# Recurrent gate and linear attention on one core: hidden matmuls in a new bank order with their waits split up, and DVE's maximum over the scores ahead of a sum of squares

## The chip, the cores and the metric

The kernel runs on one core of a Trainium2 chip. The time is device microseconds of one execution. The engines work side by side, each on a queue of its own that is taken in order, and semaphores tie them together: TensorE (PE), VectorE (DVE), ScalarE (ACT), GpSimd (POOL) and the queue that issues transfers (SP).

## The reference

From one input x (4 sequences of 512 tokens, 128 wide, layer-normalised first) two branches are computed, and their product is added to x:

```
xn = layernorm(x)
s  = linear attention(xn): 64 heads of 64, relu(q) (relu(k)^T v) per token over heads, / (q . sum k + eps), @ Wo + bo
for l in range(2):                     # the gate branch
    h = shift_token(x); q, k, v = split(h @ wqkv)          # 8 heads of 64
    q, k = l2norm(q) * q_scale, l2norm(k) * k_scale; rotary
    o = softmax(8 q k^T over this and the last window of 64 keys) @ v
    x = x + o @ wo
    h = layernorm(shift_token(x)) * ln_g + ln_b
    a, g = split(h @ w1 + b1)                               # 341 hidden columns each
    x = x + (a * gelu(g)) @ w2 + b2
out = x0 + s * silu(x)
```

## The kernel before

The gate branch comes first and the linear branch after it. The change touches the gate branch alone.

The gate branch cuts its attention into 32 tiles (2 layers, 2 pairs of sequences, 8 windows of 64 tokens; a tile has the window of both sequences of a pair on its 128 partitions). Each engine has a hand-written list for a loop over steps `for s in STEPS`, s from -3 to 38. Step s carries three tiles in different stages: scores and softmax of tile s + 1, output of tile s, projection of tile s + 3 (`LEAD` is 3), whose norms are made one step later, as "tile s + 2". Beside that, each run of four steps (`UT`) carries the feed-forward part of a unit of four tiles, spread over the turns s % 4: turn 0 the attention's output projection `wo` (L1024) and, on ACT, the gelu of an earlier unit; turn 1 the centring and the hidden product `a`; turn 2 the variance and the product with w2 (L1024 too, both go through `shifted`); turn 3 the hidden product `g`.

The lists of one step, in order, with the lines of the profile:

- PE: transposes of q and k of tile s + 1 (L952); a unit's matmul (centre L1049, variance L1055, spread L1061, or first half of wo L1024); scores of s + 1 (L965, L972); transposes of the probabilities of s (L985); projection of s + 3 (L927); product with the values of s (L1011); values of s + 1 (L939); then a wait for `second_kept` and `ot_ready` of tile s; then the unit's large matmuls (hidden L1068, or L1024).
- DVE: copy of the turned k (L694); a small unit operation (L762, L766 or L770); sum of squares of tile s + 2 (L745, `sum_squares`); maximum over the scores of s + 1 (L712, `find_max`); copy of the first half of the turned probabilities (L689); work on the weights of the linear branch (peaks L793 in steps 5 to 16, L798 in four of them, low parts L833 in steps 18 on, none in turn 0); rotary cosine part of s + 3 (L725); copy of the attention's output of s (L707, `ot_ready`); twice a reciprocal (L750) and a half of the sine part (L736); the unit's large operation (residual L758, gates L776 or L784).
- ACT: copy of the turned q (L515); weights or gelu; seed of the inverse norm of tile s + 2 (L547, L549, two small activations that wait for POOL's floor); copy of the second half of the turned probabilities (L510); eight exponentials of s + 1 (L539); values (L530); square of the projection of s + 3 (L522); in turn 1 a square (L553), in turn 2 the diagonal (L558).
- POOL: floor on the norms of tile s + 2 (L439, waits for the sum of squares); the negated maximum times the inverse norm of s + 1 (L424, waits for the maximum); four small refining steps and the product with k (L398 to L404, L451); scaling of the probabilities (L433); sum of the rotary parts (L444).

POOL's and ACT's lists, on which the prediction leans, read so in the code (middle lines of one step):

```
if is_tile(s + LEAD - 1):            # POOL
    floor_norms(s + LEAD - 1)
if is_tile(s + 1):
    negate_max(s + 1)
...
if is_tile(s + LEAD - 1):            # ACT
    seed(rn[:, n % 4, :], norm_x[:, n % 2, :], ...)
if is_tile(s):
    keep_second(s)
if is_tile(s + 1):
    exponentials(s + 1, 0)
```

PSUM has eight banks of 512 columns: 0 and 1 hold the projection, 2 and 3 the turned q and k and then the scores, 4 and 5 the turned probabilities (4 the values too), 6 (`O_BANK`) the attention's output and one sum, 7 (`F_BANK`) the unit's small results and the other sum. The three hidden matmuls of 128, 128 and 85 rows use three of them by `H_BANKS`. The next step's unit work and scores are held back until DVE has read the hidden results (`outputs_free`).

Of the kernel before, what the change touches and what calls it, by code (L numbers as in the profile page):

```python
# [46 lines left out]
TILES = DEPTH * PAIRS * BLOCKS  # L47
UT = 4
FFN_UNITS = TILES // UT
FC = UT * WIN  # L50
LEAD = 3
EDGE = SEQ + 2
HID_TILES = [(f * P, min(P, HID - f * P)) for f in range(-(-HID // P))]
NF = len(HID_TILES)
# [95 lines left out]
def gate_branch(nc, keep, weights, x, lin_w, lin_wo):  # L150
# [3 lines left out]
    with ExitStack() as ctx:  # L154
# [51 lines left out]
        p_turned, first_kept, second_kept = sem("p_turned"), sem("first_kept"), sem("second_kept")  # L206
# [62 lines left out]
            return lin_parts[:, (2 * j + part) * SPLIT:(2 * j + part + 1) * SPLIT]  # L269

        QK_BANK, S_BANK, PT_BANK, V_BANK, O_BANK, F_BANK = 0, 2, 4, 4, 6, 7
        H_BANKS = (F_BANK, O_BANK, PT_BANK + 1)
        SUMS = (O_BANK, F_BANK)
        CONSTS = 26
        NEWTON = 4
# [2 lines left out]
        def is_tile(n):  # L278
            return 0 <= n < TILES
# [340 lines left out]
        def _(dve):  # L620
# [89 lines left out]
            def find_max(n):  # L710
                dve.wait_ge(sim_ready, n + 1)
                nc.vector.tensor_reduce(smax[:, :].rearrange("p (r i) -> p r i", r=2),  # L712
                                        psum[:, S_BANK:S_BANK + 2, :].rearrange("p r (i k) -> p r i k", k=2 * WIN),
                                        AX_X, ALU.max, negate=True).then_inc(smax_ready, 1)
# [122 lines left out]
            for s in STEPS:  # L837
                if is_tile(s + 1):
                    keep_turned_k(s + 1)
                if unit_of(s, "centre") is not None:  # L840
                    keep_centred(unit_of(s, "centre"))
                if unit_of(s, "var") is not None:
                    keep_variance(unit_of(s, "var"))
                if unit_of(s, "g") is not None:
                    divide_by_deviation(unit_of(s, "g"))
                if is_tile(s + LEAD - 1):
                    sum_squares(s + LEAD - 1)
                if s == -LEAD + 1:
                    variance_of_input(1)
                if s == -LEAD + 2:  # L850
                    keep_normalised(1)
                if is_tile(s + 1):
                    find_max(s + 1)
                if is_tile(s):
                    keep_first(s)
                if s == TURN_STEP - 1:
                    scale_input(1)
                if s == TURN_STEP + 1:
                    keep_normalised(2)
                if s == TURN_STEP + 2:  # L860
                    keep_odd_input(3)
                    keep_normalised(3)
                if 0 <= s - PEAK_STEP < SPLITS:
                    find_peak(s - PEAK_STEP)
                if s in WO_PEAK_STEPS:
                    find_wo_peak(WO_PEAK_STEPS.index(s))
                if s == SCALE_STEP - 1:
                    top_of_partition()
                if s == SCALE_STEP:
                    choose_scales()  # L870
                if s in SPLIT_STEPS:
                    low_weights(SPLIT_STEPS.index(s))
                if is_tile(s + LEAD):
                    cosine_part(s + LEAD)
                if is_tile(s):
                    keep_outputs(s)
                if is_tile(s + 1):
                    inverse_sums(s + 1, 0)
                if is_tile(s + LEAD):
                    sine_part(s + LEAD, 0)  # L880
                if is_tile(s + 1):
                    inverse_sums(s + 1, 1)
                if is_tile(s + LEAD):
                    sine_part(s + LEAD, 1)
                if s == -LEAD:
                    keep_normalised(0)
                if s in PREP_STEP:
                    add_hidden_bias(PREP_STEP.index(s))
                if unit_of(s, "wo") is not None:
                    add_to_residual(unit_of(s, "wo"), wo_ready, mid_ready)  # L890
                if unit_of(s, "a") is not None:
                    apply_gates(unit_of(s, "a"))
                if unit_of(s, "w2") is not None:
                    add_to_residual(unit_of(s, "w2"), w2_ready, unit_done)
                if unit_of(s, "g") is not None:
                    keep_gates(unit_of(s, "g"))
# [7 lines left out]
        def _(pe):  # L904
# [97 lines left out]
            def times_values(n):  # L1002
                pe.wait_ge(first_kept, n + 1)
                pe.wait_ge(second_kept, n + 1)
                for b in range(2):
                    rows = both_parts(n, b)
                    for i in range(FH // 2):
                        for r in range(2):
                            head = 2 * i + r
                            first = (b * FH // 2 + i) * WIN  # L1010
                            last = nc.tensor.matmul(psum[r * HALF:(r + 1) * HALF, O_BANK, first:first + WIN],  # L1011
                                                    v_tok[rows, b, head * FD:(head + 1) * FD],
                                                    p_t[rows, r, i, b * WIN:(b + 1) * WIN], start=True, stop=True)
                    if b == 0 and where(n)[2] == 0:
                        last.then_inc(first_row, 1)
                        pe.wait_ge(first_row, n // BLOCKS + 1)
                last.then_inc(pv_ready, 1)
# [21 lines left out]
            def project_hidden(u):  # L1039
                pe.wait_ge(gated, nth(u, NF, NF - 1))  # L1040
                layer = unit_place(u)[0]
                rows = [P] * (NF - 1) + [HID_TILES[-1][1] + 1]
                for b in (1, 0):
                    last = shifted(u, w2[:, layer], lambda b, f: ffn[:, f, b, :], rows, b)
                last.then_inc(w2_ready, 1)

# [14 lines left out]
                nc.tensor.matmul(psum[:, F_BANK, :], ones_m[:, :], diag[:, :], start=True, stop=True) \  # L1061
                    .then_inc(spread_filled, 1)

            def hidden(u, part, filled):

                layer = unit_place(u)[0]
                for f, (f0, m) in enumerate(HID_TILES):
                    nc.tensor.matmul(psum[0:m, H_BANKS[f], :], w1[:, layer, part * HID + f0:part * HID + f0 + m],  # L1068
                                     h2n[:, :], start=True, stop=True).then_inc(filled, 1)

# [15 lines left out]
            for s in STEPS:  # L1086
                if is_tile(s + 1):
                    turn_qk(s + 1)
                outputs_free(s - 1)
                if unit_of(s, "wo") is not None:  # L1090
                    project_attention(unit_of(s, "wo"), 1)
                if unit_of(s, "centre") is not None:
                    centre(unit_of(s, "centre"))
                if unit_of(s, "var") is not None:
                    variance(unit_of(s, "var"))
                if unit_of(s, "g") is not None:
                    spread(unit_of(s, "g"))
                if is_tile(s + 1):
                    scores(s + 1)
                if is_tile(s):  # L1100
                    turn_probabilities(s)
                if is_tile(s + LEAD):
                    project_qk(s + LEAD)
                if is_tile(s):
                    times_values(s)
                if is_tile(s + 1):
                    project_v(s + 1)
                if is_tile(s):
                    pe.wait_ge(second_kept, s + 1)
                    pe.wait_ge(ot_ready, s + 1)  # L1110
                if s in (TURN_STEP, TURN_STEP + 1):
                    turn_input(2 + s - TURN_STEP)
                if s in PREP_STEP:
                    hidden_bias(PREP_STEP.index(s))
                if unit_of(s, "wo") is not None:
                    project_attention(unit_of(s, "wo"), 0)
                if unit_of(s, "a") is not None:
                    if unit_of(s, "centre") is not None:
                        pe.wait_ge(hc_kept, unit_of(s, "centre") + 1)
                    hidden(unit_of(s, "a"), 0, a_filled)  # L1120
                if unit_of(s, "w2") is not None:
                    if unit_of(s, "var") is not None:
                        pe.wait_ge(var_kept, unit_of(s, "var") + 1)
                    project_hidden(unit_of(s, "w2"))
                if unit_of(s, "g") is not None:
                    u = unit_of(s, "g")
                    pe.wait_ge(h2_ready, u + 1)
                    pe.wait_ge(w1_ready, unit_place(u)[0] + 1)
                    hidden(u, 1, g_filled)

            def turn_gate(c):
                for up in range(2):
# [530 lines left out]
```

## Time and profile before

| | |
|---|---|
| median of 3 runs | 900.35 us (900.14 to 902.1) |
| the profiled execution | 898.37 us, span 896.6 us |
| PE busy over the span | 90% |
| DVE busy | 73% |
| ACT busy | 60% |
| POOL busy | 44% |

The span of 40 slices of 22.4 us each, engines' busy share in tenths, and the clock that TensorE was granted, from the page of the profile:

```profile
PE   2688889999899999987889999999999999999976
DVE  6778779888888888754568485784857858487587
ACT  2566687776778787864642735536364463644635
PEclk9889999999999999999989999999999999999999
```

The gate branch takes the first 18 slices or so, the linear branch the rest. A line of the timeline gives start, duration, engine, line, operation, output and inputs with the number of instructions merged, and in brackets the time that the engine stood idle before it and what released it.

### The profile page before, as it was taken

How to read it: one execution, taken by the hardware profiler on the slowest of the kernel's cores; microseconds unless marked ns; L12 is line 12 of the kernel's file. 1: busy time of each engine (PE TensorE's matmuls, PEld its weight loads, DVE VectorE, ACT ScalarE, POOL GpSimd, SP SyncE). 2: the span in 40 equal slices, each digit the busy share in tenths (PEclk: the TensorE clock that was granted, in tenths of full speed). 3: DMA queues.
4: the chain of work that ended last, by engine and by line, in shares of the span. 5: the costliest groups of instructions: out<-in, count | busy, mean ns of one | idle time of the engine just before them, and what ended most of it. 6: DMA issues, size and time to landing. Idle time of an engine off the chain costs nothing.

```text
span 896.6 us, 37594 instructions
## 1 busy us (share of the span) xinstructions
PE 807.0 (90%) x16968; PEld 612.8 (68%) x16968; DVE 656.3 (73%) x1212; ACT 535.8 (60%) x1267; POOL 394.1 (44%) x480
## 2 busy tenths in 40 slices
PE   2688889999899999987889999999999999999976
PEld 1354545555555555553788989889898898988865
DVE  6778779888888888754568485784857858487587
ACT  2566687776778787864642735536364463644635
POOL 7665656555566666610044226062260712507110
PEclk9889999999999999999989999999999999999999
DMA  7007000000000000000610000000000000000000
GB/s 240 1 2 291 16 1 26 24 25 2 14 1 1 1 2 2 2 1 1 162 39 4 4 15 4 4 16 4 16 4 4 16 4 16 5 4 16 4 16 8
DMA packets 14512, 22.80 MB, mean 25 GB/s; under 512 B 3684, under 2 KB 11664, under 8 KB 13840
## 3 DMA queue, kind: packets, MB, share of 16 engines
q1 hardware_dynamic: 14352, 20.40, 7.3%
q8 instruction: 133, 2.18, 1.0%
q14 instruction: 27, 0.22, 0.1%
HBM read 19.34 MB, written 1.05 MB: 23 GB/s over the span
## 4 chain that ended last, share of the span: by engine, by line
PE 47%; DVE 2%; ACT 1%; issue 1%; DMA 1%; SPq 0%; ACTq 0%
PE psum L1535 20%; PE psum L1589 10%; PE psum L1544 9%; PE psum L1573 7%; DVE v_s L1441 1%; PE psum L1559 1%; ACT wo_sb L1378 1%; DMA o_s<-in_L_attn_Wo 1%; ACT o_s L1380 0%; DVE o_s L1466 0%; DVE recip L1455 0%; ACT denom L1363 0%; ACT q_s L1356 0%; SPq L1302 0%; ACT y_sb L1371 0%
## 5 line engine op out<-in xcount | busy, mean ns | idle before, releaser
L1535 PE MATMUL psum<-xn_t,lin_w 128*64 128x128 f16 x6144 | 191.5, 221 | 3.7 <-issue 3.3
L1535 PEld LDWEIGHTS psum<-xn_t,lin_w 128*64 128x64 f16 x6144 | 177.1, 111 | 17.8 <-issue 17.1
L1323 POOL TENSOR_TENSOR k_acc<-k_acc,v_s 128x1024 f32<-128x1024 f32 x49 | 115.9, 2364 | 43.8 <-ACT v_s L1350 38.6
L1391 ACT ACTIVATE lin_w<-o_s 128x256 f16<-128x256 f32 x256 | 89.6, 411 | 66.9 <-PE psum L1589 65.1
L1477 DVE TENSOR_TENSOR lin_w<-o_s,lin_w 128x256 f16<-128x256 f32 x256 | 93.0, 418 | 41.3 <-ACT lin_w L1391 41.3
L539 ACT ACTIVATE prob<-psum,negmax,rn 128x128 f32<-128x128 f32 x256 | 113.1, 465 | 4.3 <-POOL negmax L424 2.4
L1589 PE MATMUL psum<-wo_sb,lin_w 64*128 64x256 f16 (+1 forms) x2048 | 100.8, 246 | 3.1 <-DVE lin_w L1477 3.1
L1288 POOL TENSOR_TENSOR y_sb<-y_sb,y_low 128x256 f32<-128x256 f32 x7 | 5.1, 734 | 220.5 <-ACT y_low L1371 220.5
L1441 DVE TENSOR_TENSOR v_s<-psum,k_sum 128x1024 f32<-128x1024 f32 x64 | 78.4, 1224 | 18.3 <-PE psum L1535 17.5
L1466 DVE TENSOR_TENSOR o_s<-psum,recip 128x512 f32<-128x512 f32 x128 | 88.5, 691 | 4.4
L1544 PE MATMUL psum<-xn_t,lin_w 128*128 128x256 f16 x768 | 90.4, 276 | 1.0 <-PEq L154 1.0
L1589 PEld LDWEIGHTS psum<-wo_sb,lin_w 64*128 64x128 f16 x2048 | 76.1, 95 | 16.5 <-DVE lin_w L1477 3.2
L1350 ACT ACTIVATE v_s<-psum 128x1024 f32<-128x1024 f32 x49 | 50.2, 1024 | 60.3 <-PE psum L1544 60.3
L1356 ACT ACTIVATE q_s<-psum 128x1024 f32<-128x1024 f32 x64 | 65.4, 1022 | 31.2 <-PE psum L1535 31.2
L433 POOL TENSOR_TENSOR prob<-prob,rinv 128x512 f32<-128x512 f32 x64 | 65.6, 1040 | 38.7 <-DVE rinv L750 38.4
L1544 PEld LDWEIGHTS psum<-xn_t,lin_w 128*128 128x128 f16 x768 | 73.5, 99 | 11.9 <-issue 1.2
L1573 PE MATMUL psum<-v_s,q_s 64*64 64x65 f32 x4096 | 69.4, 220 | 8.7 <-DVE o_s L1466 4.4
L1573 PEld LDWEIGHTS psum<-v_s,q_s 64*64 64x64 f32 x4096 | 64.5, 134 | 15.7 <-DVE o_s L1466 5.5
L927 PE MATMUL psum<-wqkv_sb,res 128*64 128x512 f32 x256 | 66.4, 642 | 5.7 <-ACT qk_sq L522 3.8
L1068 PE MATMUL psum<-h2n,w_sb 128*128 128x512 f32 (+1 forms) x96 | 45.1, 605 | 17.2 <-issue 14.8
L539 ACT ACTIVATION_READ_ACCUMULATOR prob<-psum,negmax,rn 128x1 f32 x256 | 54.5, 213 | 0.0
L444 POOL TENSOR_TENSOR gate<-gate,qk_sin 128x1024 f32<-128x1024 f32 x22 | 51.9, 2359 | 3.0 <-DVE qk_sin L736 3.0
(165 smaller groups left out, 1342.6 us busy)
## 6 DMA issues: line engine op xcount, KB each, us to landing
o_s<-in_L_attn_Wo SPq DMA_DIRECT2D x16, 256.0 KB, 6.7
lin_w<-in_L_attn_Wq SPq DMA_DIRECT2D x1, 2048.0 KB, 7.7
lin_w<-in_L_attn_Wk SPq DMA_DIRECT2D x1, 2048.0 KB, 13.1
lin_w<-in_L_attn_Wv SPq DMA_DIRECT2D x1, 2048.0 KB, 17.5
lin_w<-in_L_attn_Wo SPq DMA_DIRECT2D x4, 512.0 KB, 3.3
wqkv_sb<-in_L_ffn_wqkv SPq DMA_DIRECT2D x2, 768.0 KB, 5.0
lin_w<-in_L_attn_x SPq DMA_DIRECT2D x2, 512.0 KB, 6.2
lin_w<-rotary SPq DMA_DIRECT2D x1, 1024.0 KB, 7.5
```

What stands on the lines that cost most here:

```text
L433: nc.gpsimd.tensor_tensor(prob[:, heads, :], prob[:, heads, :], rinv[:, heads].unsqueeze(2).broadcast_to([P, FH // 2, 2 * WIN]), ALU.mult) ...
L539: e = nc.scalar.activation(prob[:, h, :], psum[:, S_BANK + half, i * 2 * WIN:(i + 1) * 2 * WIN], ACT.Exp, bias=negmax[:, h:h + 1], scale=r ...
L927: last = nc.tensor.matmul(psum[b * HALF:(b + 1) * HALF, QK_BANK + a, :], res[:, 2 * pair + b, w * WIN:(w + 1) * WIN], wqkv[:, layer, a * I ...
L1323: nc.gpsimd.tensor_tensor(k_acc[:, :, :], k_acc[:, :, :], k_parts[n], ALU.add).then_inc(k_added, 1)
L1391: nc.scalar.activation(o_half(c, piece, HIGH), o_piece(piece), ACT.Copy).then_inc(o_high, 1)
L1441: nc.vector.tensor_tensor(v_s[:, :, g * GH:(g + 1) * GH], by_head("v", g).rearrange("p n s -> p s n"), k_sum[:, :].unsqueeze(2).broadcast_ ...
L1466: nc.vector.tensor_tensor(to, by_token(g)[:, :, :, 0:LD].rearrange("p h s j -> p j h s"), by, ALU.mult).then_inc(taken["out"], 1)
L1477: nc.vector.tensor_tensor(o_half(c, piece, LOW), o_piece(piece), o_half(c, piece, HIGH), ALU.subtract) \
L1535: last = nc.tensor.matmul(by_head(kind, g)[h * HALF:(h + 1) * HALF, n, :], weight(WEIGHT[kind], i, a), xn_t[:, b, t, h, :], start=(k == 0) ...
L1544: last = nc.tensor.matmul(by_pair(g)[:, n, :], weight(WEIGHT["k"], g * GH + 2 * n, a, heads=2), xn_t[:, b, t, :, :].rearrange("p h s -> p ...
L1573: last = nc.tensor.matmul(by_token(g)[u * HALF:(u + 1) * HALF, h, n, 0:LD + 1], q_s[rows, s, :], v_s[rows, s, 0:LD + 1], start=True, stop= ...
L1589: last = nc.tensor.matmul(psum[:, Y_BANK + u, 0:halves * DIM].rearrange("p (a n) -> p a n", n=DIM), o_half(c, piece, part)[rows, row * WT: ...
```

## The change

Three edits. `H_BANKS` becomes banks 7, 5, 6 in place of 7, 6, 5, so the last hidden matmul and not the second goes to the output's bank. PE's wait for `second_kept` and `ot_ready` behind the values of s + 1 is gone; in its place `times_values(n)` waits for the output copy of tile n - 1, the first half of wo and the last hidden matmul wait for that of tile s, and the product with w2 waits for it before its second sequence (bank 6) alone. On DVE, for s of 1 and more, the maximum over the scores of tile s + 1 stands ahead of the sum of squares of tile s + 2. POOL's and ACT's lists of the gate branch stay as they are.

```
-        H_BANKS = (F_BANK, O_BANK, PT_BANK + 1)
+        H_BANKS = (F_BANK, PT_BANK + 1, O_BANK)
...
-                if is_tile(s + LEAD - 1):
+                if is_tile(s + LEAD - 1) and s < 1:
                     sum_squares(s + LEAD - 1)
...
                 if is_tile(s + 1):
                     find_max(s + 1)
+                if is_tile(s + LEAD - 1) and s >= 1:
+                    sum_squares(s + LEAD - 1)
...
             def times_values(n):
                 pe.wait_ge(first_kept, n + 1)
                 pe.wait_ge(second_kept, n + 1)
+                if n:
+                    pe.wait_ge(ot_ready, n)
...
                 for b in (1, 0):
+                    if b == 0:
+                        pe.wait_ge(ot_ready, min(UT * (u + 2) + 3, TILES))
                     last = shifted(u, w2[:, layer], lambda b, f: ffn[:, f, b, :], rows, b)
...
                 for f, (f0, m) in enumerate(HID_TILES):
+                    if f == NF - 1:
+                        pe.wait_ge(ot_ready, tiles)
...
-                if is_tile(s):
-                    pe.wait_ge(second_kept, s + 1)
-                    pe.wait_ge(ot_ready, s + 1)
...
                 if unit_of(s, "wo") is not None:
+                    pe.wait_ge(ot_ready, min(s + 1, TILES))
                     project_attention(unit_of(s, "wo"), 0)
```

On DVE, in the middle of a step of turn 3 (L770 is the unit's small operation, L745 the sum of squares, L712 the maximum, L689 the first copy of the turned probabilities):

```order
 L694 COPY k_t<-psum 128x2x4x64 [waits qk_turned]
 L770 TENSOR_TENSOR h2n<-hc,psum 128x512 [waits spread_filled]
-L745 TENSOR_REDUCE norm_x<-qk_sq 128x16 [waits newton,sq_ready]
-L712 TENSOR_REDUCE smax<-psum 128x8 [waits sim_ready]
+L712 TENSOR_REDUCE smax<-psum 128x8 [waits sim_ready]
+L745 TENSOR_REDUCE norm_x<-qk_sq 128x16 [waits newton,sq_ready]
 L689 COPY p_t<-psum 128x512 [waits p_turned]
```

The reduction that waits for the scores (`sim_ready`) now comes first, and the one whose input is there a step earlier stands behind it.

On PE, at the end of a step of turn 3, before (L1011 product with the values, L939 values of the next tile, L1068 hidden, L952 next step's transposes):

```order
L1011 MATMUL psum<-p_t,v_tok 64x64 [waits second_kept,first_kept]
L1011 MATMUL psum<-p_t,v_tok 64x64 x15
L939 MATMUL psum<-wqkv_sb,res 64x512 [waits first_kept]
L939 MATMUL psum<-wqkv_sb,res 64x512
L1068 MATMUL psum<-h2n,w_sb 128x512 [waits h2_ready,w1_ready,ot_ready,second_kept]
L1068 MATMUL psum<-h2n,w_sb 128x512
L1068 MATMUL psum<-h2n,w_sb 85x512
L952 MATMUL psum<-ident,gate 128x128 [waits exp_ready,rot_ready]
```

And the same place with the change (the added lines shift the numbers, L1076 is the hidden matmul):

```order
L1015 MATMUL psum<-p_t,v_tok 64x64 [waits ot_ready,second_kept,first_kept]
L1015 MATMUL psum<-p_t,v_tok 64x64 x15
L941 MATMUL psum<-wqkv_sb,res 64x512 [waits first_kept]
L941 MATMUL psum<-wqkv_sb,res 64x512
L1076 MATMUL psum<-h2n,w_sb 128x512 [waits w1_ready,h2_ready]
L1076 MATMUL psum<-h2n,w_sb 128x512
L1076 MATMUL psum<-h2n,w_sb 85x512 [waits ot_ready]
L954 MATMUL psum<-ident,gate 128x128 [waits exp_ready,rot_ready]
```

The wait for the output copy moved from the first hidden matmul to the third; the order of the matmuls is unchanged.

## Rows read from the trace of the kernel before

**Rows 1.** The page's first part: busy time of each engine.

```profile
PE 807.0 (90%) x16968; PEld 612.8 (68%) x16968; DVE 656.3 (73%) x1212; ACT 535.8 (60%) x1267; POOL 394.1 (44%) x480
```

**Rows 2.** Timeline of PE: probability transposes, steps 4, 20 to 24, 28.

```profile
88.42 1.09 PE L985 MATMUL psum<-ident,prob 128*128 128x128 f32 x8
...
274.59 1.09 PE L985 MATMUL psum<-ident,prob 128*128 128x128 f32 x8
...
284.62 1.09 PE L985 MATMUL psum<-ident,prob 128*128 128x128 f32 x8
...
295.94 1.09 PE L985 MATMUL psum<-ident,prob 128*128 128x128 f32 x8
...
307.42 1.09 PE L985 MATMUL psum<-ident,prob 128*128 128x128 f32 x8
...
319.68 1.09 PE L985 MATMUL psum<-ident,prob 128*128 128x128 f32 x8
...
365.01 1.09 PE L985 MATMUL psum<-ident,prob 128*128 128x128 f32 x8
```

**Rows 3.** Waits by line, 90 to 400 us: engine, line, releaser, us, times, longest.

```profile
PE psum L1068 <- issue: 14.8, 12, 2.5
```

**Rows 4.** Timeline of DVE, gates of step 21, then steps 23 and 24.

```profile
291.30 2.40 DVE L784 SCALAR_TENSOR_TENSOR ffn<-psum,b_sb,g_act 128x512 f32<-128x512 f32 x3
...
306.92 1.21 DVE L745 TENSOR_REDUCE norm_x<-qk_sq 128x16 f32<-128x1024 f32 x1
308.05 1.21 DVE L712 TENSOR_REDUCE smax<-psum 128x8 f32<-128x1024 f32 x1
309.18 0.68 DVE L689 COPY p_t<-psum 128x512 f32<-128x512 f32 x1
...
312.75 0.16 DVE L750 RECIPROCAL rinv<-rsum 128x4 f32<-128x4 f32 x1
...
314.07 2.46 DVE L776 TENSOR_SCALAR g_act<-psum,b_sb 128x512 f32<-128x512 f32 x3
...
319.83 1.23 DVE L712 TENSOR_REDUCE smax<-psum 128x8 f32<-128x1024 f32 x1 [1.36 <-PE psum L972]
...
325.86 0.18 DVE L750 RECIPROCAL rinv<-rsum 128x4 f32<-128x4 f32 x1 [0.46 <-ACT prob L539]
```

**Rows 5.** Timeline of POOL, step 23: the floor on the norms.

```profile
308.22 0.24 POOL L439 TENSOR_SCALAR norm_x<-norm_x 128x16 f32<-128x16 f32 x1 [2.83 <-DVE norm_x L745]
```

**Rows 6.** Timeline of ACT, steps 22 to 25.

```profile
303.76 1.27 ACT L558 ACTIVATE diag<-ident,rstd 128x128 f32<-128x128 f32 x4
...
308.49 0.22 ACT L547 ACTIVATE norm_ln<-norm_x 128x16 f32<-128x16 f32 x1 [1.94 <-POOL norm_x L439]
...
309.58 0.46 ACT L539 ACTIVATE prob<-psum,negmax,rn 128x128 f32<-128x128 f32 x1
...
321.36 0.21 ACT L547 ACTIVATE norm_ln<-norm_x 128x16 f32<-128x16 f32 x1
...
322.20 0.45 ACT L539 ACTIVATE prob<-psum,negmax,rn 128x128 f32<-128x128 f32 x1
...
327.86 0.60 ACT L515 ACTIVATE q_t<-psum 128x512 f32<-128x512 f32 x1
```

**Rows 7.** Timeline of ACT and DVE, step 2: copied q to maximum.

```profile
64.63 0.59 ACT L515 ACTIVATE q_t<-psum 128x512 f32<-128x512 f32 x1
...
66.63 1.22 DVE L712 TENSOR_REDUCE smax<-psum 128x8 f32<-128x1024 f32 x1 [0.65 <-PE psum L972]
```

**Rows 8.** Timeline of PE: unit matmuls ahead of the scores, steps 22, 23, 24.

```profile
293.75 1.05 PE L1055 MATMUL psum<-mean_col,hsq 128*128 128x1 f32 x8
...
305.18 1.10 PE L1061 MATMUL psum<-diag,ones_m 128*128 128x512 f32 x2 [0.39 <-ACT diag L558]
...
316.58 1.95 PE L1024 MATMUL psum<-o_t,fwo_sb 128*64 128x257 f32 x16
```

**Rows 9.** Timeline of PE, step 4: the same sixteen matmuls, behind a wait.

```profile
83.69 3.55 PE L1024 MATMUL psum<-o_t,fwo_sb 128*64 128x256 f32 x16
```

More of the change, by code:

```diff
@@ L271, in gate_branch @@
         QK_BANK, S_BANK, PT_BANK, V_BANK, O_BANK, F_BANK = 0, 2, 4, 4, 6, 7
-        H_BANKS = (F_BANK, O_BANK, PT_BANK + 1)
+        H_BANKS = (F_BANK, PT_BANK + 1, O_BANK)
         SUMS = (O_BANK, F_BANK)
@@ L845, in _ @@
                     divide_by_deviation(unit_of(s, "g"))
-                if is_tile(s + LEAD - 1):
+                if is_tile(s + LEAD - 1) and s < 1:
                     sum_squares(s + LEAD - 1)
@@ L853, in _ @@
                     find_max(s + 1)
+                if is_tile(s + LEAD - 1) and s >= 1:
+                    sum_squares(s + LEAD - 1)
                 if is_tile(s):
@@ L1004, in times_values @@
                 pe.wait_ge(second_kept, n + 1)
+                if n:
+                    pe.wait_ge(ot_ready, n)
                 for b in range(2):
@@ L1043, in project_hidden @@
                 for b in (1, 0):
+                    if b == 0:
+                        pe.wait_ge(ot_ready, min(UT * (u + 2) + 3, TILES))
                     last = shifted(u, w2[:, layer], lambda b, f: ffn[:, f, b, :], rows, b)
@@ L1062, in spread, with hidden @@
                     .then_inc(spread_filled, 1)
-            def hidden(u, part, filled):
+            def hidden(u, part, filled, tiles):
                 layer = unit_place(u)[0]
                 for f, (f0, m) in enumerate(HID_TILES):
+                    if f == NF - 1:
+                        pe.wait_ge(ot_ready, tiles)
                     nc.tensor.matmul(psum[0:m, H_BANKS[f], :], w1[:, layer, part * HID + f0:part * HID + f0 + m],
@@ L1107, in _ @@
                     project_v(s + 1)
-                if is_tile(s):
-                    pe.wait_ge(second_kept, s + 1)
-                    pe.wait_ge(ot_ready, s + 1)
                 if s in (TURN_STEP, TURN_STEP + 1):
@@ L1115, in _ @@
                 if unit_of(s, "wo") is not None:
+                    pe.wait_ge(ot_ready, min(s + 1, TILES))
                     project_attention(unit_of(s, "wo"), 0)
@@ L1119, in _ @@
                         pe.wait_ge(hc_kept, unit_of(s, "centre") + 1)
-                    hidden(unit_of(s, "a"), 0, a_filled)
+                    hidden(unit_of(s, "a"), 0, a_filled, min(s + 1, TILES))
                 if unit_of(s, "w2") is not None:
@@ L1128, in _ @@
                     pe.wait_ge(w1_ready, unit_place(u)[0] + 1)
-                    hidden(u, 1, g_filled)
+                    hidden(u, 1, g_filled, min(s + 1, TILES))
             def turn_gate(c):
```

## The prediction

> **What bounds the kernel now.** I read the page's busy shares first, then the timeline of PE over the gate branch, then the waits, and last DVE, ACT and POOL step by step. PE is busy for 90% of the span [rows 1]; the change lies in the gate branch alone, so the linear branch should keep its time. The transposes of the probabilities (L985) start as the scores end, once a step, and mark the steps: 274.59, 284.62, 295.94, 307.42 and 319.68 us [rows 2], so 10.03, 11.32, 11.48 and 12.26 us for steps 20 to 24, 45.09 us for one round of four turns. From step 4 to step 28 it is 365.01 - 88.42 = 276.59 us for 24 steps. Within a step PE stands still mostly ahead of the hidden matmuls: 14.8 us in 12 waits [rows 3], marked "issue" since the wait for the output copy stands alone in PE's queue. That is the wait that the change takes away. The reader should see that the other engines are not far behind PE: DVE runs from the sum of squares (306.92) through to the gates (314.07 and 2.46 more) without an idle bracket [rows 4].
>
> **The removed wait and the bank order.** With banks 7, 5, 6 two of three hidden matmuls run while DVE still copies the output. If PE alone set the pace, the 14.8 us [rows 3] would go, and 1 to 2 us of small waits ahead of w2, so at most about 16 us. The other end is nothing: PE reaches the next transposes sooner and then waits for the gates, the exponentials or the copied q. I take nothing, because the third edit slows those others beyond PE, as follows. The new wait in `times_values` is for a copy one step old; it holds nothing.
>
> The Trainium skill speaks for the gain: its page Perfetto Trace Analysis (Matmuls) says that independent groups of matmuls should rotate through PSUM banks, so that reading one out overlaps the next group. By that the sum would be 898.37 - 16; it is the first rival below.
>
> **The swapped reductions.** Before, the sum of squares filled the time in which PE computes the scores; its input is ready a step earlier. Now DVE stands before the maximum until the scores are there, and the sum of squares follows. In step 24 DVE waited 1.36 us for the scores even with the sum of squares ahead [rows 4]. The swap does not bring the exponentials forward either. POOL takes the floor of the norms, which needs the sum of squares (it waited 2.83 us for it in step 23 [rows 5]), ahead of the negated maximum; ACT takes the seed, which needs the floor, ahead of the exponentials. Both lists are unchanged, so the maximum gains nothing by coming first, and the exponentials now stand behind maximum plus sum of squares.
>
> I call F the start of the maximum in a step, just as the scores end, and work out the next F.
>
> - Maximum to exponentials: 1.13 us to the next DVE start (308.05 to 309.18), sum of squares 1.21, from its end (308.13) to ACT's seed 0.36 (308.49), from there to the first exponential 0.84 (321.36 to 322.20) [rows 4, 6]. Together F + 3.54. In step 23 it was 309.58 - 307.47 = 2.11 behind the scores' end.
> - ACT free for the next q: exponentials, values and square take 327.86 - 322.20 = 5.66 [rows 6]: F + 9.20. From the start of that copy to the next maximum at least 66.63 - 64.63 = 2.00 us [rows 7]. **Turn 0 takes 11.20 us** (ACT bound).
> - DVE: the second reciprocal waits for the exponentials, 325.86 - 322.20 = 3.66 behind their start [rows 4, 6]: F + 7.20, and with its half sine 0.66 (two such pairs are 314.07 - 312.75 = 1.32) DVE is free at F + 7.86. The chain before it is no later: 2.26 for both reductions and 312.75 - 309.18 = 3.57 for the rest is 5.83 to the first reciprocal.
> - **Turn 1**: gates 2.40, then the variance matmuls 0.05 later, and 295.94 - 293.75 = 2.19 to the next transposes, 0.15 more to the maximum (319.68 against 319.83) [rows 2, 4, 8]: 7.86 + 2.40 + 0.05 + 2.19 + 0.15 = 12.65.
> - **Turn 2**: the diagonal starts when ACT is free, the spread 305.18 - 303.76 = 1.42 later, then 307.42 - 305.18 = 2.24 and 0.15 [rows 2, 6, 8]: 9.20 + 3.81 = 13.01.
> - **Turn 3**: gates 2.46, then 0.05, then 319.68 - 316.58 = 3.10 and 0.15 [rows 2, 4, 8]: 7.86 + 5.76 = 13.62.
>
> A round is 50.48 us against 45.09, 5.4 more. PE is done with its hidden matmuls at about F + 8.1 in each, so the removed wait buys nothing.
>
> Six rounds from step 4 to 28 make 302.9. Four steps have a second peak reduction, which outlasts the exponentials' wait by about 0.4 each: 1.6. Step 17 has a chain of small operations for the scales, about 1. Step 5 has no gates yet: minus 0.4. That is 305.1 against 276.59: **28.5 us more**. Steps 1 to 3, 28 and 29 are swapped too; at 1.2 to 1.4 us each, as in a round, another **6.5 us**. Steps up to 0 and from 30 on have no swap. Sum 35 us on the profiled 898.37, which makes 933.4; the median of the runs shown lies 1.98 above the profiled one. I take 934 for the median.
>
> Bounds. Below: the operations behind the maximum may pack more tightly where ACT's idle time before was real cover. In ACT's terms a step's exponentials come 1.4 us later, and part of that fits before the copied q; I price that as the third rival, 920. Above: each wait of PE grows, and the clock may fall.
>
> **Clock.** PE's sixteen L1024 matmuls took 3.55 us in step 4 [rows 9] against 1.95 in step 24 [rows 8]: the level of 1.2 GHz in place of 2.4, 1.6 us for one group. With the same PE work spread over 50.5 us in place of 45.1, this may come more often. The Trainium skill's page TensorE: Matmul & The Clock Gate (HAM oscillation) says that pauses between groups of matmuls let the clock fall, and the next group starts slow. Here I expect pauses of 1.3 to 2.2 us split over a step. The clock is worth a rival, not a term of the sum.
>
> **The rivals.**
> - Faster: the swap is harmless, since the maximum is ready up to 1.1 us sooner where the sum of squares used to run past the scores, and PE still sets the pace. Then the gain is 14.8 plus the small waits: **884**. For it: PE's 90% and the waits of rows 3. Against it: the order of POOL and ACT. It decides itself where exponentials start less than 2.1 us behind the scores' end; by the sum they start 3.5 behind.
> - No change: gain and loss cancel, 900. It needs the swap to cost only 0.5 us a step, though a full 1.13 us reduction leaves its cover.
> - Half: the exponentials' delay is partly taken by ACT's slack (about 2.3 us a round, of 5.4): 3.1 a round, 7.25 rounds, 22 us, so about **920**.
> - Clock: one slow group of 1.6 us in each round and a second in half of them, about 2.4 a round, 17 us on top: **950**.
>
> **How the numbers follow.** Chances: the sum as worked out, 926 to 942, 0.62; half 0.17; clock 0.13; faster 0.05; no change 0.03. The likeliest is 934. A range of 915 to 945 leaves out the clock's upper part, no change and faster, some 2 in 10. A measurement of this kernel can tell about 0.2% from no change. Faster by more than that 0.05, within 0.02, slower 0.93.
>
> **What would show it.** In the profile with the change: DVE's maximum with an idle bracket "PE psum L974" of 1 to 2.5 us in nearly every step; the sum of squares directly behind it; first exponential 3.5 us behind the maximum's start; the hidden matmuls without their 0.7 to 1.8 us ahead of them, but ACT's or DVE's names as releasers of the next scores, variance, spread and L1028 matmuls; rounds of 50.5 us; an unchanged linear branch. Wrong would be: rounds below 46 us, or exponentials that start right behind the maximum, or a granted clock that is often at its lower level.

## The result and the profile with the change

The changed kernel takes 935.43 us in the median of 5 runs (933.75 to 938.59) against 900.35 before, a ratio of 1.0383 with a 95% interval of 1.0364 to 1.0401 (estimated from the single runs, so not exactly the quotient of the two medians). Its profiled execution took 936.42 us with a span of 934.6, 38.0 above the span of before.

The page's first part, its second and the granted clock, for the changed kernel:

```profile
PE 821.3 (88%) x16968; PEld 615.8 (66%) x16968; DVE 653.9 (70%) x1212; ACT 533.4 (57%) x1267; POOL 393.4 (42%) x480
...
PE   2777788888888888887789999999999999999986
DVE  6777668777887867665457668485866847677487
ACT  2565667576767777876462553636446363553635
...
PEclk9999889999999999999999999999999999999999
```

Against [rows 1] every engine runs the same instructions and fills less of a longer span: DVE, ACT and POOL are busy no longer than before, and all wait longer. PE's record shows 14.3 us more for the same 16968 matmuls, which was not taken apart. The timeline of PE at the same place as [rows 2], the transposes of the probabilities in steps 20 to 24 (PE's lines are shifted: L985 is L987 now, the scores' L972 is L974, the sixteen matmuls of L1024 are L1028):

```profile
297.35 1.09 PE L987 MATMUL psum<-ident,prob 128*128 128x128 f32 x8
...
308.56 1.09 PE L987 MATMUL psum<-ident,prob 128*128 128x128 f32 x8
...
320.91 1.09 PE L987 MATMUL psum<-ident,prob 128*128 128x128 f32 x8
...
333.99 1.09 PE L987 MATMUL psum<-ident,prob 128*128 128x128 f32 x8
...
347.24 1.09 PE L987 MATMUL psum<-ident,prob 128*128 128x128 f32 x8
```

Turns 0 to 3 take 11.21, 12.35, 13.08 and 13.25 us, a round 49.89 against 45.09. Step 23 on DVE, which answers to [rows 4]:

```profile
334.14 1.22 DVE L712 TENSOR_REDUCE smax<-psum 128x8 f32<-128x1024 f32 x1 [0.56 <-PE psum L974]
335.28 1.21 DVE L745 TENSOR_REDUCE norm_x<-qk_sq 128x16 f32<-128x1024 f32 x1
336.41 0.68 DVE L689 COPY p_t<-psum 128x512 f32<-128x512 f32 x1
...
341.36 0.18 DVE L750 RECIPROCAL rinv<-rsum 128x4 f32<-128x4 f32 x1 [0.69 <-ACT prob L539]
...
342.03 2.05 DVE L776 TENSOR_SCALAR g_act<-psum,b_sb 128x512 f32<-128x512 f32 x3
...
347.39 1.22 DVE L712 TENSOR_REDUCE smax<-psum 128x8 f32<-128x1024 f32 x1 [2.70 <-PE psum L974]
```

The same step on POOL and ACT, which answers to [rows 5] and [rows 6]:

```profile
336.58 0.24 POOL L439 TENSOR_SCALAR norm_x<-norm_x 128x16 f32<-128x16 f32 x1 [4.61 <-DVE norm_x L745]
336.79 0.20 POOL L424 TENSOR_TENSOR negmax<-smax,rn 128x8 f32<-128x8 f32 x1
```

```profile
336.86 0.22 ACT L547 ACTIVATE norm_ln<-norm_x 128x16 f32<-128x16 f32 x1 [3.73 <-POOL norm_x L439]
...
337.71 0.45 ACT L539 ACTIVATE prob<-psum,negmax,rn 128x128 f32<-128x128 f32 x1
```

The maximum is done at 335.36, but POOL does not turn to it before the floor of the norms, at 336.79, and ACT starts the exponentials at 337.71, 3.57 us behind the maximum's start. Before they started 2.1 us behind the scores' end. DVE's second reciprocal waits for them, and the gates for it.

On PE, the hidden matmuls no longer wait (no bracket), and the next L1028 waits for the gates instead:

```profile
337.91 1.15 PE L1015 MATMUL psum<-p_t,v_tok 128*64 128x64 f32 x32 [0.95 <-DVE p_t L689]
338.86 1.06 PE L941 MATMUL psum<-wqkv_sb,res 128*64 128x512 f32 x4
339.85 2.84 PE L1076 MATMUL psum<-h2n,w_sb 128*128 128x512 f32 x6
342.53 1.04 PE L954 MATMUL psum<-ident,gate 128*128 128x128 f32 x8
344.14 1.96 PE L1028 MATMUL psum<-o_t,fwo_sb 128*64 128x257 f32 x16 [0.57 <-DVE g_act L776]
```

Where the 38.0 us of span came from, by the starts of these transposes in both timelines: steps 0 to 1 1.5 less, steps 1 to 4 4.1 more, steps 4 to 28 29.6 more (306.16 against 276.59), steps 28 to 30 4.1 more, step 30 nothing (8.85 both), and all behind it, with the linear branch, 1.8 more. Two of these pieces hold a difference of the granted clock: the profiled kernel before ran step 0 at 0.85 of full speed and the changed one at 1.00, which is the 1.5 us, and step 3 of the kernel before took 12.53 us at 0.86, where the version with the new banks alone (e2 below) took 10.84 at 1.00.

### The profile page after: what moved, and what is told of

Read it like the earlier page. It is cut to its first block and busy times, and to the rows that moved or that the text cites. A ratio compares the mean times of both kernels' runs of the same rounds, so it can differ in the third digit from the quotient of the medians.

```text
span 934.6 us, 37569 instructions
## 1 busy us (share of the span) xinstructions
PE 821.3 (88%) x16968; PEld 615.8 (66%) x16968; DVE 653.9 (70%) x1212; ACT 533.4 (57%) x1267; POOL 393.4 (42%) x480
## 3 DMA queue, kind: packets, MB, share of 16 engines
HBM read 19.34 MB, written 1.05 MB: 22 GB/s over the span
## 5 line engine op out<-in xcount | busy, mean ns | idle before, releaser
L712 DVE TENSOR_REDUCE smax<-psum 128x8 f32<-128x1024 f32 x32 | 39.2, 1224 | 46.0 <-PE psum L974 46.0
L1015 PEld LDWEIGHTS psum<-p_t,v_tok 128*64 128x64 f32 (+1 forms) x1024 | 34.4, 140 | 54.9 <-DVE p_t L689 53.3
L547 ACT ACTIVATE norm_ln<-norm_x 128x16 f32<-128x16 f32 x32 | 6.9, 216 | 108.1 <-POOL norm_x L439 108.1
## 6 DMA issues: line engine op xcount, KB each, us to landing
lin_w<-in_L_attn_Wk SPq DMA_DIRECT2D x1, 2048.0 KB, 12.2
```

## The experiments

Each kernel is compared with runs of the kernel before that were made beside it; their medians were 900.3 to 900.5 us. "Turns" are the times from one step's probability transposes to the next, for the round from step 20.

| kernel | median us | ratio to before (95%) | turns 0, 1, 2, 3 |
|---|---|---|---|
| before | 900.35 | | 10.03, 11.32, 11.48, 12.26 |
| changed | 935.43 | 1.0383 (1.0364 to 1.0401) | 11.21, 12.35, 13.08, 13.25 |
| e1 swap only | 938.39 | 1.0410 (1.0381 to 1.0439) | 11.20, 12.36, 13.09, 13.25 |
| e2 banks and waits only | 894.97 | 0.9939 (0.9913 to 0.9965) | 9.96, 10.96, 11.19, 11.86 |
| e3 changed, POOL's maximum first | 932.50 | 1.0362 (1.0330 to 1.0394) | 11.21, 12.34, 13.02, 13.24 |
| e4 e3, seed amid exponentials | 916.76 | 1.0175 (1.0143 to 1.0207) | 10.16, 11.57, 11.95, 12.46 |
| e5 sum of squares later still | 963.19 | 1.0698 (1.0669 to 1.0727) | 11.82, 13.91, 14.59, 14.81 |
| e6 swap in even steps | 915.71 | 1.0167 (1.0133 to 1.0201) | 11.22, 10.85, 13.10, 11.86 |
| e6b swap in odd steps | 909.00 | 1.0113 (1.0077 to 1.0149) | 9.96, 12.35, 11.20, 13.25 |
| e7 e2, seed amid exponentials | 899.14 | 0.9981 (0.9963 to 1.0000) | 9.96, 11.15, 11.41, 12.04 |
| e8 e5, low part later | 951.58 | 1.0574 (1.0546 to 1.0601) | 11.80, 12.94, 13.68, 13.84 |
| e9 e2, peaks in even steps | 891.72 | 0.9910 (0.9884 to 0.9937) | 9.96, 10.95, 11.18, 11.86 |

### Each half alone

e1 is the kernel before with the third edit only:

```
-                if is_tile(s + LEAD - 1):
+                if is_tile(s + LEAD - 1) and not (s >= 1):
                     sum_squares(s + LEAD - 1)
...
                 if is_tile(s + 1):
                     find_max(s + 1)
+                if is_tile(s + LEAD - 1) and (s >= 1):
+                    sum_squares(s + LEAD - 1)
```

> The kernel before with the third edit alone: DVE's maximum ahead of the sum of squares for s of 1 and more; banks and waits as before. Theory (the loss is the swap's alone, and the waits matter nothing while ACT and DVE set the pace): 933 to 938 us, like the changed kernel's 935.4; PE stands again ahead of the hidden matmuls. Rival (the new waits or banks cost something of the 35 us): clearly below 930. Rival (the waits still pay under the swap): over 940.

It took 938.39 us, 0.4 us above that range: the swap alone makes the whole loss, and its round from step 20 is that of the changed kernel to 0.01 us (49.90 and 49.89). It is 3 us slower than the changed kernel. That comes in part from the rounds with a second peak reduction: there turns 1 and 3 take 13.03 and 13.93 us (steps 9 and 11) against 12.63 and 13.51, since DVE's output copy is late there and PE's hidden matmuls behind it hold the gates. So the split waits are worth some 0.4 us in each of four such steps, 1.6 us in all. The rest is no clear gain of the waits: in the two profiled executions steps 0 and 1 together took 2.6 us more in e1, at a granted clock of 0.85 and 0.89 against 1.00 and 1.00 in the changed kernel, and the intervals of the two ratios overlap.

e2 is the changed kernel without the swap:

```
-                if is_tile(s + LEAD - 1) and s < 1:
+                if is_tile(s + LEAD - 1):
                     sum_squares(s + LEAD - 1)
...
-                if is_tile(s + LEAD - 1) and s >= 1:
-                    sum_squares(s + LEAD - 1)
```

> The changed kernel without the swap: banks 7, 5, 6 and the split waits, the sum of squares ahead of the maximum in every step. Theory (DVE and ACT stand right behind PE in the kernel before, so only part of PE's 14.8 us comes back: about 0.4 us at each gates step and a little ahead of w2): 893 to 898 us. Rival (PE alone set the pace): 884 us. Rival (no change, the wait was covered throughout): 900.

It took 894.97 us: faster than before by 0.6%, a third of what the waits on PE promised. Its PE timeline in step 23 shows who came next:

```profile
311.28 2.84 PE L1074 MATMUL psum<-h2n,w_sb 128*128 128x512 f32 x6
313.96 1.04 PE L952 MATMUL psum<-ident,gate 128*128 128x128 f32 x8
315.36 1.96 PE L1026 MATMUL psum<-o_t,fwo_sb 128*64 128x257 f32 x16 [0.37 <-DVE g_act L776]
```

The 0.76 us ahead of the hidden matmuls became 0.37 us behind them, for the gates. A round got 1.12 us shorter (43.97 against 45.09), and part was given back in steps 5 and 6, which took 12.56 and 13.18 us against 11.79 and 11.32 before, at a lower granted clock. The two lines are that stretch in e2, its first and second step: start and end, length, busy time of PE, its weight loads, DVE, ACT and POOL with their instructions, and third from the end the granted clock:

```profile
98.00:110.00 12.00, 9.51 (x104) 6.71 (x103) 8.53 (x13) 8.05 (x26) 7.31 (x14) 0.83 0.01 2
110.00:124.00 14.00, 11.36 (x112) 6.52 (x109) 8.55 (x13) 8.30 (x27) 6.81 (x11) 0.78 0.01 1
```

The kernel before had 0.91 and 0.95 there.

### Where the swapped loss hangs

e3 is the changed kernel, with POOL's negated maximum ahead of the floor:

```
-                if is_tile(s + LEAD - 1):
+                if is_tile(s + LEAD - 1) and s < 1:
                     floor_norms(s + LEAD - 1)
...
                 if is_tile(s + 1):
                     negate_max(s + 1)
+                if is_tile(s + LEAD - 1) and s >= 1:
+                    floor_norms(s + LEAD - 1)
```

> The changed kernel, and POOL takes the negated maximum ahead of the floor of the norms for s of 1 and more; ACT's list as it is. Theory (ACT's seed, ahead of the exponentials in its list, holds them even when the negated maximum is there early): 934 to 937 us, no change against 935.4, with negmax about 1.2 us behind the maximum's start and the exponentials still 3.5 behind it; perhaps 0.1 us a step later by the order on POOL. Rival (POOL's order alone holds the exponentials): about 900 to 912 us.

932.50 us, and the same rounds as the changed kernel within 0.06 us a turn. The range forecast missed it by 1.5 us; the intervals of the ratios overlap. The mechanism shows in step 21, the maximum on DVE, its negation on POOL, the seed and the first exponential on ACT:

```profile
307.09 1.22 DVE L714 TENSOR_REDUCE smax<-psum 128x8 f32<-128x1024 f32 x1 [0.67 <-PE psum L976]
...
308.39 0.21 POOL L424 TENSOR_TENSOR negmax<-smax,rn 128x8 f32<-128x8 f32 x1 [1.67 <-DVE smax L714]
...
309.80 0.21 ACT L549 ACTIVATE norm_ln<-norm_x 128x16 f32<-128x16 f32 x1 [3.09 <-POOL norm_x L439]
...
310.65 0.45 ACT L541 ACTIVATE prob<-psum,negmax,rn 128x128 f32<-128x128 f32 x1
```

The exponentials' input is ready at 308.60, and they start at 310.65, behind a seed in ACT's queue that belongs to another tile. Moving POOL's list alone frees nothing. ACT's list alone was not moved in any run; in the changed kernel's step 23 the negated maximum ends at 336.99 and the exponentials start at 337.71, so by these rows that move could bring them forward by 0.7 us at most (an estimate).

e4 moves the seed too, behind the first four exponentials:

```
+                n = s + LEAD - 1
-                if is_tile(s + LEAD - 1):
+                if is_tile(n) and s < 1:
                     seed(rn[:, n % 4, :], ...)
...
                 if is_tile(s + 1):
                     exponentials(s + 1, 0)
+                if is_tile(n) and s >= 1:
+                    seed(rn[:, n % 4, :], ...)
```

> The changed kernel, POOL takes the negated maximum ahead of the floor, and ACT takes the seed behind the first four exponentials instead of ahead of all, for s of 1 and more. Theory (the loss is the exponentials' place behind the sum of squares): first exponential 1.6 to 1.9 us behind the maximum's start, last one about 1.5 us earlier, rounds of about 46.5 us, whole kernel 905 to 912 us. Rival (DVE's own lost cover, 1.13 us a step, is the loss, whatever ACT does): 928 to 936 us.

916.76 us: over half of the loss is gone, and the time lies outside both forecasts. The first exponential came slightly ahead of where it was expected; step 23, maximum on DVE, first exponential on ACT, then the second reciprocal and the gates on DVE:

```profile
321.05 1.23 DVE L717 TENSOR_REDUCE smax<-psum 128x8 f32<-128x1024 f32 x1 [0.56 <-PE psum L979]
...
322.59 0.46 ACT L541 ACTIVATE prob<-psum,negmax,rn 128x128 f32<-128x128 f32 x1
...
327.50 0.17 DVE L755 RECIPROCAL rinv<-rsum 128x4 f32<-128x4 f32 x1
...
328.16 2.05 DVE L781 TENSOR_SCALAR g_act<-psum,b_sb 128x512 f32<-128x512 f32 x3
```

It is 1.54 us behind the maximum's start (1.6 to 1.9 forecast), with a round of 46.14 us from step 20, near the 46.5 expected. The total was higher mainly because that round was used for all: in steps 8 to 16, with the peak reductions, rounds take 49.1 and 49.6 us. The changed kernel takes 50.4 in both, so the earlier exponentials help least where DVE has a reduction or two more. So the 40 us between e2 and the changed kernel have two parts: some 19 us by the exponentials' place in the queues (the changed kernel against e4) and some 22 us that stay (e4 against e2). Both readings, mine and the rival, hold a share. In step 23 what stays is DVE's own order: DVE stands idle for 0.56 us ahead of the maximum, as the sum of squares no longer fills that time, and then has no idle bracket up to the gates, not even ahead of the second reciprocal, so the exponentials hold nothing there; turns 1 and 3 are 0.6 us longer than in e2. Turns 0 and 2, 0.2 and 0.8 us longer, were not taken apart. The seed's new place, which costs 4 us in e7 below, may have a share in them.

e5 moves the sum of squares one place further back:

```
                 if is_tile(s + 1):
                     find_max(s + 1)
+                if is_tile(s):
+                    keep_first(s)
                 if is_tile(s + LEAD - 1) and s >= 1:
                     sum_squares(s + LEAD - 1)
-                if is_tile(s):
-                    keep_first(s)
```

> The changed kernel with DVE's sum of squares moved one place further back, behind the first copy of the turned probabilities, for s of 1 and more. Theory (the exponentials hang on the end of the sum of squares): first exponential 4.1 us behind the maximum's start instead of 3.5, so 0.5 to 0.6 us a step later over 29 steps: 948 to 953 us against 935.4. Rival (the loss is PE's wait for the first copy, 24 us in the waits of PE and more in those of its weight loads): that copy now comes 1.1 us earlier, and the time falls to 915 to 925 us.

963.19 us, 10 us above the forecast. The rival, by which PE's wait for the first copy is the loss, falls. Turn 0 grew by 0.61 us as expected, but turns 1 to 3 by 1.5 in the later rounds. Step 21 shows what I had not counted, DVE's low part and POOL's floor:

```profile
323.67 1.21 DVE L745 TENSOR_REDUCE norm_x<-qk_sq 128x16 f32<-128x1024 f32 x1
324.80 1.28 DVE L833 SCALAR_TENSOR_TENSOR lin_w<-lin_w,w_scale 128x1024 f16<-128x1024 f32 x1
...
324.97 1.21 POOL L439 TENSOR_SCALAR norm_x<-norm_x 128x16 f32<-128x16 f32 x1 [3.42 <-DVE norm_x L745]
```

A floor over 16 columns takes 0.24 us elsewhere; it took 1.21 here and ended at 326.18, 0.10 us behind the low part. e8 tests that by moving the low part behind the cosine part:

```
-                if s in SPLIT_STEPS:
-                    low_weights(SPLIT_STEPS.index(s))
                 if is_tile(s + LEAD):
                     cosine_part(s + LEAD)
+                if s in SPLIT_STEPS:
+                    low_weights(SPLIT_STEPS.index(s))
```

> The version with the sum of squares behind the first copy (963.2 us), and DVE's low part of the weights (L833, two inputs from SBUF) moved behind the cosine part. In that version POOL's floor took 1.1 to 1.2 us instead of 0.24 in the steps where it ran beside a low part. Theory (the low part holds POOL off SBUF, and with it the exponentials): the floor takes 0.24 us again, turns 1, 2 and 3 of the later rounds get 0.9 us shorter in 11 steps, 951 to 955 us. Rival (the long floor is POOL's own, or something else holds the exponentials): 960 to 965 us.

951.58 us, 11.6 less and in the range; turns 1 to 3 take 12.94, 13.68 and 13.84, and the floor of step 21 is short again (below). The count was off: with sums of squares up to step 29 only nine steps have both, not 11, and in step 29, where no cosine part is left to stand between them, the floor kept its 1.21 us. So the order freed eight steps, in each of which the first exponential came 0.96 us sooner (4.16 us behind the maximum in place of 5.12): about 7.7 us. The rest is not the floor's own time. Step 16, without a low part in either, took 13.40 us in e5 at a granted clock of 0.87 and 11.80 here at 1.00; steps 19 and 25, at 0.89 in e5 and 1.00 here, gained 0.7 and 1.0 us beyond the floor's share. Whether the long floor brought the lower clock of these steps is not shown.

```profile
321.52 0.24 POOL L439 TENSOR_SCALAR norm_x<-norm_x 128x16 f32<-128x16 f32 x1 [3.41 <-DVE norm_x L745]
```

What is left, 951.6 against 935.4, is 0.56 us a step over 29 steps, and each turn of the round from step 20 is 0.59 or 0.60 us longer than in the changed kernel: the exponentials do hang on the end of the sum of squares.

### Does every step pay

e6 and e6b have the swap in even or in odd steps alone (`s >= 1 and s % 2 == 0`, or `== 1`, in the two conditions of the changed kernel).

> The changed kernel with the swap in even steps alone (turns 0 and 2), in odd steps the sum of squares ahead again. Theory (each swapped step pays for itself: turn 0 about 1.25 us, turn 2 about 1.9, seven of each): 895 + 22 = 917 us, between 912 and 921, with turns 1 and 3 at 11.0 and 11.9 us as without the swap. Rival (the loss sits in the steps with gates, turns 1 and 3): 895 to 900 us.

> The changed kernel with the swap in odd steps alone (turns 1 and 3). Theory: 1.4 us in each of 15 steps, 895 + 21 = 916 us, between 911 and 920, and together with the even steps the whole loss of 40 us against the version without the swap. Rival (only steps with gates lose, since DVE is full there alone): 930 to 935 us.

915.71 and 909.00 us. The later rounds are nearly additive: against e2 the round from step 20 costs 3.06 us more with the even steps swapped, 2.79 with the odd and 5.92 with both, and each swapped turn is longer, by 1.26 and 1.91 us (turns 0 and 2) and 1.39 each (turns 1 and 3). Every turn pays, with gates or without; both rivals fall. The totals, 20.7 and 14.0 us, add to 34.8 of 40.5; e6b came below its forecast of 911 to 920. In steps 1 to 8 the two excesses are 3.2 and 6.8 us, and with both swaps 12.2, so part of the missing sum arises there, in the stretch in which the clock falls too. I did not separate it further.

### A version that beats both

e7 is e2 with POOL's and ACT's orders of e4.

> Banks and split waits without the swap, and POOL's negated maximum ahead of the floor, ACT's seed behind the first four exponentials, for s of 1 and more. Theory (without the swap ACT bounds turn 2 alone, by the diagonal, and DVE and PE the other turns, so exponentials that come up to 0.5 us earlier help little): 891 to 896 us against 895.0. Rival (the exponentials bound every step there too): 880 to 888 us. Rival (the later seed delays the norms and the turned q and k): over 898 us.

899.14 us, 4.2 us above e2, by the last of the three ways it could go; the intervals of the ratios just touch, and in the round from step 20 the turns with a difference, 1 to 3, are each 0.2 us longer. The rows of step 22 on ACT and DVE say why: the first exponential at 298.55, and the second reciprocal on DVE at 302.56, 4.01 us later instead of 3.66 [rows 4, 6], as the two small activations of the seed now stand between the exponentials. The exponentials themselves started only 0.12 us sooner behind the maximum (1.61 us against 1.73 in e2). With the sum of squares ahead of the maximum the seed ran while ACT waited for the maximum anyway.

```profile
298.55 0.46 ACT L541 ACTIVATE prob<-psum,negmax,rn 128x128 f32<-128x128 f32 x1
...
300.30 0.22 ACT L549 ACTIVATE norm_ln<-norm_x 128x16 f32<-128x16 f32 x1
300.56 0.22 ACT L551 ACTIVATE rn<-norm_ln 128x16 f32<-128x16 f32 x1
...
302.56 0.18 DVE L755 RECIPROCAL rinv<-rsum 128x4 f32<-128x4 f32 x1 [0.21 <-ACT prob L541]
```

e9 is e2 with the peak reductions in pairs in the even steps, where DVE has idle time:

```
-                if 0 <= s - PEAK_STEP < SPLITS:
-                    find_peak(s - PEAK_STEP)
+                if s % 2 == 0 and 0 <= s - 6 < SPLITS:
+                    find_peak(s - 6)
+                    find_peak(s - 5)
```

> Banks and split waits without the swap (895.0 us), with DVE's peaks over the weights two at a time in even steps 6 to 16 instead of one in each of steps 5 to 16. Theory (DVE bounds the odd steps, with gates, and has idle time in the even ones): turns 1 and 3 of the two peak rounds fall from 12.0 and 12.9 us to about 11.0 and 11.9, turns 0 and 2 stay within 0.3: 889 to 892 us. Rival (the reductions only move to the even steps): 894 to 896 us.

891.72 us, 0.9% faster than the kernel before (0.9884 to 0.9937) and the fastest here; its interval overlaps that of e2. In steps 8 to 12 the turns are 11.09, 10.83, 11.88 and 11.74: the odd ones fell as forecast, turn 0 rose by about 0.9 us, more than the 0.3 allowed, and turn 2 is 11.88 in the second of these rounds too, where e2 took 11.18. Its DVE rows in step 12 show the reason: the output copy, for which the first half of wo waits, now stands behind 2.33 us of peaks.

```profile
183.04 2.33 DVE L793 TENSOR_REDUCE w_peak<-lin_w 128x1 f32<-128x1024 f32 x2
185.30 1.21 DVE L725 TENSOR_TENSOR gate<-psum,rot_gain 128x1024 f32<-128x1024 f32 x1
186.43 0.68 DVE L707 COPY o_t<-psum 128x512 f32<-128x512 f32 x1
...
189.16 0.69 DVE L758 TENSOR_TENSOR res<-res,psum 128x512 f32<-128x512 f32 x1 [0.73 <-PE psum L1027]
```

## Why the prediction came out

The forecast was 934 us, the measured median 935.43, with slower as the likeliest side. The mechanism is confirmed; that the total came so near is in part luck. The sum gave 35 us on the profiled execution and 38.0 were measured there, while the medians differ by 35.1; and the parts were off with both signs. Step by step:

- **The exponentials 3.54 us behind the maximum's start**: measured 3.57. Right, and right in its cause: with POOL's list alone moved they stay there (e3), with both moved they start at 1.54 (e4).
- **Turn 0, 11.20 us, ACT bound**: measured 11.21. Right.
- **The sign on DVE, 1 to 2.5 us idle ahead of the maximum in nearly every step**: only turns 0 and 2 show it (2.70 and 1.09 us in the round from step 20); turns 1 and 3 have 0.56 to 0.67.
- **Turns 1 and 3, 12.65 and 13.62**: measured 12.35 and 13.25. The term that was mis-sized is the gates, taken at 2.40 and 2.46 us and measured at 2.05. The rows of before [rows 4] held a wait in them: the merged line is three instructions, and the third waited for the last hidden matmul. With the hidden matmuls done in time the three take 2.05.
- **Turn 2, 13.01**: measured 13.08. Right.
- **Steps 4 to 28, 28.5 us more**: measured 29.6, but by errors of both signs. The first round was forecast at 50.1 us and took 53.6, the two peak rounds 102.6 in sum and took 100.9, the last two 101.0 and took 99.8. The first round's excess lies in the intervals from steps 5 and 6, 14.09 and 15.04 us, at a granted clock of 0.85 and 0.73. Step 17 took 14.28 at 0.92, where e1 took 13.60 at 1.00. So the clock rival came true in part, as some 4 us in these two places; in the last two rounds the turns are equal to 0.01 us, so it stayed far from its 17 us.
- **Steps outside, 6.5 us**: 4.1 and 4.1 measured, and two pieces without a term: 1.5 less at step 0 and 1.8 more behind step 30. Step 0 goes by the clock: 9.2 us at a granted clock of 1.00 (the changed kernel, e3, e6b), 10.7 to 11.1 at 0.82 to 0.85 (the kernel before, e1, e2, e6). Step 29 was priced at 1.2 to 1.4 us and took 2.9 more, about 1.5 of it by the clock (an estimate): 13.25 us at 0.87, where e6b, swapped in that step too, took 11.76 at 1.00. The 1.8 us behind step 30 stay open.
- **The removed waits buy nothing**: missed in part. Under the swap they are worth some 0.4 us in each of four steps with two peak reductions, 1.6 us; the changed kernel is 3 us faster than e1, but the rest of that is not shown to be theirs. Without the swap they are worth 5.5 us (e2).
- **The rival that gave 884**: its wait was real and its size was read rightly, but it is not how much comes back, by e2's 0.37 us for the gates. The Trainium skill's page Perfetto Trace Analysis (Matmuls), on rotating banks so that reading out overlaps the next group, holds here in direction: in step 23 of e2 the output copy runs from 311.34 to 312.02, inside the hidden matmuls (311.28 to 314.12). It pays only up to the engine that is next.

The third rival, ACT's slack, fell too: every turn lost 1.0 to 1.6 us, and e6 and e6b found no turn that took the swap for nothing.

## What to carry to other kernels

Filling work that stands ahead of a wait is not in the wait's way as long as it fits into it. Behind the wait it delays what follows, and so does all that hangs on its result: here 1.3 to 1.9 us a turn against e2. Before moving an instruction up, follow its result through the queues of its readers: here two engines had the other tile's work ahead of it, and freeing POOL alone gave nothing. The idle time ahead of an instruction bounds what removing its wait can give, and the next engine's distance says how much of it comes.

## What the hardware showed unexpectedly

A POOL operation over 16 columns took 1.21 us instead of 0.24 when it began beside a DVE operation with two operands from SBUF (L833, 1.28 us, one operand fp32 and one fp16), and ended with it; beside DVE's reductions, its copies out of PSUM and its cosine part, which reads one operand from PSUM, it kept 0.24. In e5 that put 0.96 us on the critical chain in nine steps, and e8 took it away in eight of them by order alone. The kernel before has it too, where it holds nobody visibly: in step 23 POOL's L402 took 1.05 us beside L833, against 0.20 in step 24 without it. The Trainium skill's page SBUF — State Buffer (Who interferes with whom) says that a DVE instruction with two SBUF inputs contends with a GpSimd instruction that reads SBUF, as its second input comes through the shared read interface; the rows of e5 and e8 agree.

The granted clock fell further in the intervals from steps 5 and 6 than before, in e2 to 0.83 and 0.78 and in the changed kernel to 0.85 and 0.73 against 0.91 and 0.95, though e2 is faster as a whole. The level is 1.2 GHz in place of 2.4 in parts of these stretches: the scores' matmuls took 1.92 us ahead of the changed kernel's step 7 mark (last line, PE's timeline) against 1.04.

```profile
123.73 0.65 PE L954 MATMUL psum<-ident,rot_third 128*128 128x128 f32 x4 [0.88 <-ACT prob L539]
127.02 2.08 PE L1067 MATMUL psum<-diag,ones_m 128*128 128x512 f32 x2 [2.64 <-ACT diag L558]
129.03 0.64 PE L967 MATMUL psum<-mask_h,ident_h 64*64 64x512 bf16 x4
129.46 1.92 PE L974 MATMUL psum<-k_t,q_t 64*64 64x128 f32 x32
```

Here PE had waited 0.88 and 2.64 us between short groups. What decides in which of these steps the clock falls, no run here separates. Its price shows in steps that two kernels share: step 16 took 13.40 us at 0.87 in e5 and 11.80 at 1.00 in e8, with the same instructions. In the changed kernel's step 29 PE stood 2.82 us ahead of the product with the values, which then took 1.98 us against 1.15 in step 23.
